# Two attentions of a float32 hybrid model: the first-pass scores of the next head group start one step earlier

## The edit

In both attentions, step `kt` now computes the first-pass tile that step `kt + 1` did, so that the last step of a group computes the first tile of the group after the next. The maxima lie in two halves by the parity of the group. The maxima of the next group are negated after step 2, and transposed and added right after step 3, ahead of `qk`. The set-up block computes the four maxima that the first step no longer does. In the causal attention `qk` projects group `hg + 3` where it projected `hg + 2`, and so the norm of the next batch, its transposition and the latent's norm are done earlier.

```diff
-LATENT_AT = {(1, 1): (0, 1), (1, 2): (1, 2), (1, 3): (2, 4), (2, 0): (4, 6), (2, 1): (6, 9)}
+LATENT_AT = {(1, 0): (0, 2), (1, 1): (2, 5), (1, 2): (5, 9)}
...
-    mx = sb("mx", [P, NT, HJ])
+    mx = sb("mx", [P, 2, NT, HJ])
...
-    tiles = range(NT)[::-1]
+    tiles = (0, 3, 2, 1)
     y_banks = c.banks[2:4]
-    turn_at = (1, 0)
+    turn_at = (0, 3)
...
             turn_max(pe, 0, 0, 1)
-            pe.wait_ge(A.free.s, A.released(0, "k", 1))
-            pe.wait_ge(D.free.s, D.released(0, "turn", 0))
+            pe.wait_ge(A.free.s, A.released(0, "k", 2))
+            for j in MAX_ORDER:
+                scores(pe, 0, 1, tiles[0], j)
+            pe.wait_ge(D.free.s, D.released(0, "max", 1, tiles[0], MAX_ORDER[-1]))
...
                     for kt in range(NT):
+                        group, tile = (hg + 1 + (kt + 1) // NT) % HG, tiles[(kt + 1) % NT]
                         scores_t(hg, kt, 0)
-                        if hg and kt == 0:
-                            pe.wait_ge(A.free.s, A.released(it, "k", after))
-                        scores(pe, it, after, tiles[kt], MAX_ORDER[0])
-                        scores(pe, it, after, tiles[kt], MAX_ORDER[1])
+                        if kt == NT - 1:
+                            pe.wait_ge(A.free.s, A.released(it, "k", group) if hg else A.all_free(it))
+                        scores(pe, it, group, tile, MAX_ORDER[0])
+                        scores(pe, it, group, tile, MAX_ORDER[1])
...
                         beside(hg, kt)
-                    if hg == 2:
+                        if kt == NT - 1:
+                            turn_max(pe, it, after, hg + 1)
+                    if hg == 1:
                         pe.wait_ge(c.xt_moved.s, c.xt_moved.at(it, 1))
-                    qk(pe, it, (hg + 2) % HG)
-                    turn_max(pe, it, after, hg + 1)
+                    qk(pe, it, (hg + 3) % HG)
                     values(hg, NT - 1)
...
                 for hg in range(HG):
                     after = (hg + 1) % HG
                     for kt in range(NT):
+                        group, tile = (hg + 1 + (kt + 1) // NT) % HG, tiles[(kt + 1) % NT]
                         for j in MAX_ORDER:
-                            maximum(dve, it, after, tiles[kt], j)
+                            maximum(dve, it, group, tile, j)
                         beside(hg, kt)
-                        for step in norm[:2]:
+                        if kt == NT - 2:
+                            negate_max(dve, it, after)
+                        if kt == NT - 1:
+                            put_max(dve, it, after)
+                        for step in norm[:3 if kt == 0 else 2]:
                             norm.pop(0)()
-                    negate_max(dve, it, after)
-                    put_max(dve, it, after)
...
# the first attention (its qk projected group hg + 3 before too)
+                        if kt == NT - 1:
+                            turn_max(pe, it, after, hg + 1)
                     qk(pe, it, (hg + 3) % HG)
-                    turn_max(pe, it, after, hg + 1)
                     values(hg, NT - 1)
```

More of the change, by code:

```diff
@@ L878, in maximum @@
             w.scratch[:, turn, 0:n], bank[:, 0:n], w.mask[:, T - n:T], 1.0, -3e38, ALU.add, ALU.max,
-            mx[:, qi, j:j + 1])
+            mx[:, hg % 2, qi, j:j + 1])
         ins.then_inc(D.free.s, 1)
@@ L883, in negate_max @@
         dve.wait_ge(D.free.s, D.released(it, "max", hg, tiles[-1], MAX_ORDER[-1]))
-        nc.vector.tensor_scalar(slots[:, :, :, 0], mx, -1.0, None, ALU.mult).then_inc(c.max_ready.s, 1)
+        nc.vector.tensor_scalar(slots[:, :, :, 0], mx[:, hg % 2], -1.0, None, ALU.mult).then_inc(c.max_ready.s, 1)
     def turn_max(pe, it, hg, k):
@@ L897, in put_max @@
         nc.vector.tensor_tensor(qs[:, hg, :], qs[:, hg, :], bank[:], ALU.add).then_inc(D.free.s, 1)
-    A.open(4)
-    D.open(w.first_uses + max_uses, whole=False)
+    A.open(6, whole=False)
+    D.open(w.first_uses + max_uses + HJ, whole=False)
     c.first_step.open(w.first_links)
@@ L914, in _ @@
             qk(pe, 0, 1)
+            qk(pe, 0, 2)
             pe.wait_ge(A.free.s, A.released(0, "k", 0))
@@ L927, in _ @@
             keep_qk(act, 0, 1)
+            keep_qk(act, 0, 2)
         @block.vector
@@ L941, in _ @@
             put_max(dve, 0, 0)
+            for j in MAX_ORDER:
+                maximum(dve, 0, 1, tiles[0], j)
         @block.gpsimd
@@ L1035, in beside @@
                         turn_xn(nc, c, pe, it)
-                    if (hg, kt) == (1, 1):
+                    if (hg, kt) == (1, 0):
                         pe.wait_ge(D.free.s, D.released(it, "xt", 1))
                         w.project_latent(pe, it)
-                    if (hg, kt) == (2, 2):
+                    if (hg, kt) == (1, NT - 1):
                         w.turn_latent(pe, it)
@@ L1057, in _ @@
                             values(hg, kt - 1)
-                        scores(pe, it, after, tiles[kt], MAX_ORDER[2])
+                        scores(pe, it, group, tile, MAX_ORDER[2])
                         scores_t(hg, kt, 1)
-                        scores(pe, it, after, tiles[kt], MAX_ORDER[3])
+                        scores(pe, it, group, tile, MAX_ORDER[3])
                         beside(hg, kt)
-                    if hg == 2:
+                        if kt == NT - 1:
+                            turn_max(pe, it, after, hg + 1)
+                    if hg == 1:
                         pe.wait_ge(c.xt_moved.s, c.xt_moved.at(it, 1))
-                    qk(pe, it, (hg + 2) % HG)
-                    turn_max(pe, it, after, hg + 1)
+                    qk(pe, it, (hg + 3) % HG)
                     values(hg, NT - 1)
@@ L1070, in _ @@
                 pe.wait_ge(D.free.s, D.released(it, "reciprocals", HG - 2))
-                pe.wait_ge(A.free.s, A.released(it, "k", 1))
+                pe.wait_ge(A.free.s, A.released(it, "k", 2))
                 for i in range(NT):
@@ L1079, in _ @@
                         mm.then_inc(c.y_full.s, 1)
-                pe.wait_ge(D.free.s, D.released(it, "turn", 0))
+                pe.wait_ge(D.free.s, D.released(it, "max", 1, tiles[0], MAX_ORDER[-1]))
             pe.wait_ge(c.y_free.s, c.y_free.at(B, 0))
@@ L1100, in _ @@
                                                  scale=0.25).then_inc(A.free.s, 2)
-                        if (hg, kt) == (2, 0):
+                        if (hg, kt) == (1, 0):
                             act.wait_ge(D.free.s, D.released(it, "xt", 1))
@@ L1104, in _ @@
                                 .then_inc(c.xt_moved.s, 1)
-                    keep_qk(act, it, (hg + 2) % HG)
+                    keep_qk(act, it, (hg + 3) % HG)
                     act.wait_ge(O.full.s, O.may_read(it))
@@ L1262, in maximum @@
         bank = D.read("max", hg, qi, j)
-        nc.vector.tensor_reduce(mx[:, qi, j:j + 1], bank[:], AX, ALU.max).then_inc(D.free.s, 1)
+        nc.vector.tensor_reduce(mx[:, hg % 2, qi, j:j + 1], bank[:], AX, ALU.max).then_inc(D.free.s, 1)
     def negate_max(dve, it, hg, ve):
         dve.wait_ge(D.free.s, D.released(it, "max", hg, NT - 1, MAX_ORDER[-1]))
-        ve.link(nc.vector.tensor_scalar(max_hi[:], mx, -1.0, None, ALU.mult))
+        ve.link(nc.vector.tensor_scalar(max_hi[:], mx[:, hg % 2], -1.0, None, ALU.mult))
         nc.vector.tensor_copy(slots[:, :, :, DH], max_hi.bitcast(F32))
-        nc.vector.scalar_tensor_tensor(out=slots[:, :, :, DH + 1], in0=mx, scalar=-1.0, in1=max_hi.bitcast(F32),
+        nc.vector.scalar_tensor_tensor(out=slots[:, :, :, DH + 1], in0=mx[:, hg % 2], scalar=-1.0, in1=max_hi.bitcast(F32),
                                        op0=ALU.mult, op1=ALU.subtract).then_inc(c.max_ready.s, 1)
@@ L1285, in full_attention @@
     A.open(6, whole=False)
-    D.open(max_uses, whole=False)
+    D.open(max_uses + HJ, whole=False)
     c.first_step.open(1)
@@ L1305, in _ @@
             turn_max(pe, 0, 0, 1)
+            pe.wait_ge(c.qk_parts.s, c.qk_parts.at(0, 2))
+            for j in MAX_ORDER:
+                scores(pe, 0, 1, 0, j)
             pe.wait_ge(A.free.s, A.released(0, "k", 2))
-            pe.wait_ge(D.free.s, D.released(0, "turn", 0))
+            pe.wait_ge(D.free.s, D.released(0, "max", 1, 0, MAX_ORDER[-1]))
         @block.scalar
@@ L1327, in _ @@
             put_max(dve, 0, 0)
+            for j in MAX_ORDER:
+                maximum(dve, 0, 1, 0, j)
         @block.gpsimd
@@ L1432, in _ @@
                     for kt in range(NT):
+                        ahead = ((hg + 1 + (kt + 1) // NT) % HG, (kt + 1) % NT)
                         scores_t(hg, kt, 0)
[L1434 to L1437, removed]
+                        if kt == NT - 1:
+                            pe.wait_ge(c.qk_parts.s, c.qk_parts.at(it, hg + 1))
+                        scores(pe, it, *ahead, MAX_ORDER[0])
+                        scores(pe, it, *ahead, MAX_ORDER[1])
                         if (hg, kt) == (0, 1):
@@ L1441, in _ @@
```

(18 more changed lines are left out.)

## What the kernel has to compute

```python
# layer 1: 16 heads of 16, no mask
att = einsum('bhqd,bhkd->bhqk', q, k) / sqrt(16)
out = einsum('bhqk,bhkd->bhqd', softmax(att), v)
y = out.transpose(0, 2, 1, 3).reshape(B, T, D) @ Wo.T
# layer 7: 16 heads of 16, causal, keys and values from a latent of 64
c_kv = layernorm(x @ Wd_kv.T) * gamma + beta
tmp = einsum('bshd,hdl->bhsl', x.reshape(B, S, H, DH), absorbed_k)
scores = einsum('bhsl,btl->bhst', tmp, c_kv) / sqrt(16)
attn = softmax(where(tril, scores, -inf))
ctx = einsum('bhst,bthd->bshd', attn, v_full)
out = ctx.reshape(B, S, 256) @ W_o.T
```

## Where the time went without the edit

| what | value |
|---|---|
| median of 3 runs | 2753.08 us (2749.47 to 2757.79) |
| the profiled execution: its time, its span | 2759.75 us, 2757.7 us |
| PE, DVE, ACT, POOL busy | 86%, 52%, 29%, 27% |
| mean granted TensorE clock | 0.913 |
| steady part of the first attention, of the causal one | about 50 to 395 us, 2325 to 2664 us |
| L1263, a first-pass maximum, first attention | 272 times, 685 ns each |
| PE busy in 240.00:280.00 | 39.46 of 40.00 us |
| PE busy in 2420.00:2460.00 | 37.42 of 40.00 us |

### One profiled run, no edit

One profiled execution on the slowest core, in us unless ns is written; L12 is line 12 of the kernel. 1 busy time (PEld: TensorE's weight loads), 2 busy tenths in 40 slices (PEclk: granted clock), 3 DMA queues, 4 the chain that ended last, 5 costly groups with the idle time before them and its releaser, 6 DMA issues. The chain is left out here.

```text
span 2757.7 us, 38736 instructions
## 1 busy us (share of the span) xinstructions
PE 2385.3 (86%) x13872; PEld 1667.5 (60%) x13872; DVE 1443.3 (52%) x4329; ACT 797.7 (29%) x1375; POOL 741.2 (27%) x927
## 2 busy tenths in 40 slices
PE   6999983968999999759489999999999766999985
PEld 3445443754656566547377888888888643545553
DVE  4576655337464747443454333333344565566566
ACT  3565552430101111234222222222232011333330
POOL 1111115224453545343211222222221100222220
PEclk9999995998999999869789999999999786999997
DMA  4940005231000000143300000000000000000000
GB/s 161 332 124 1 1 24 191 84 106 77 1 1 0 1 1 1 62 167 89 128 28 16 15 2 16 16 1 16 16 1 1 1 27 0 1 1 1 1 1 31
DMA packets 70473, 120.30 MB, mean 44 GB/s; under 512 B 4688, under 2 KB 61520, under 8 KB 68240
## 3 DMA queue, kind: packets, MB, share of 16 engines
q1 hardware_dynamic: 63472, 99.15, 11.3%
q0 software_dynamic: 6816, 18.69, 1.8%
HBM read 61.38 MB, written 56.44 MB: 43 GB/s over the span
## 5 line engine op out<-in xcount | busy, mean ns | idle before, releaser
L2072 PE MATMUL banks<-lin_parts 128*128 128x512 f32 x1152 | 306.5, 412 | 19.3 <-DVE lin_parts L2328 15.8
L2263 DVE TENSOR_TENSOR lin_rows<-banks,back 128x512 f32<-128x512 f32 x128 | 88.6, 692 | 390.8 <-PE banks L2085 390.7
L2072 PEld LDWEIGHTS banks<-lin_parts 128*128 128x128 f32 x1152 | 212.4, 193 | 76.0 <-issue 31.6
L1263 DVE TENSOR_REDUCE back<-banks 128x1 f32<-128x512 f32 x272 | 172.5, 685 | 80.2 <-PE banks L1257 78.5
L2393 POOL TENSOR_TENSOR lin_rows<-lin_rows,back 128x256 f32<-128x256 f32 x112 | 82.5, 736 | 454.8 <-ACT back L2226 453.3
L1866 POOL TENSOR_TENSOR lin<-lin 128x512 f32<-128x512 f32 x80 | 101.5, 1269 | 240.3 <-DVE lin L1803 240.3
L868 PE MATMUL banks<-back 32*128 32x128 f32 (+3 forms) x544 | 153.7, 497 | 13.3 <-DVE back L877 13.1
L1679 PE MATMUL banks<-xt,back 128*128 128x512 f32 x320 | 149.2, 610 | 9.9 <-PEq L417 9.9
L1480 ACT ACTIVATE back<-banks 128x1024 f32<-128x1024 f32 x128 | 128.8, 1033 | 66.5 <-PE banks L1372 66.5
L1780 ACT ACTIVATE lin<-banks 128x512 f32<-128x512 f32 x64 | 38.2, 597 | 344.0 <-PE banks L1728 205.8
L488 PE MATMUL banks<-moe_weights,moe_parts 128*128 x468 | 130.4, 415 | 0.5 <-DVE moe_parts L738 0.4
(11 more groups left out here) (318 smaller groups left out, 5244.8 us busy)
## 6 DMA issues: line engine op xcount, KB each, us to landing
sorted_rows<-empty_tile SPq DMA_DIRECT2D x16, 2064.0 KB, 19.6
moe<-ffn SPq DMA_DIRECT2D x16, 768.0 KB, 5.3
moe<-sorted_rows SPq DMA_DIRECT2D x78, 129.0 KB, 2.1
moe<-results SPq DMA_DIRECT2D x16, 512.0 KB, 4.9
back<-p_raw SPq DMA_DIRECT2D x8, 1024.0 KB, 5.2
lin_late<-p_late SPq DMA_DIRECT2D x2, 2048.0 KB, 9.3
back<-p SPq DMA_DIRECT2D x1, 3600.0 KB, 16.4
back<-p SPq DMA_DIRECT2D x2, 1792.0 KB, 8.3
```

Of the source, the lines that this page charges most:

```text
L1263: nc.vector.tensor_reduce(mx[:, qi, j:j + 1], bank[:], AX, ALU.max).then_inc(D.free.s, 1)
L2072: mm = nc.tensor.matmul(bank[:], wp[:, a, m, kd, r * P:(r + 1) * P], xp[:, b, x, kd, :], start=((a, x, kd) == (0, 0, 0)), stop=((a, x, kd) ...
```

## On the chip

Change in run time: +1.4%.

The changed kernel takes 2791.93 us, median of 4 runs (2790.20 to 2801.78), against 2754.67 us before in the same comparison: ratio 1.0145, 95% interval 1.0115 to 1.0174. It is 37 us slower, where 2760 us had been forecast.

A forecast was written before the change was run, and what follows sets the result against it. TensorE was taken to bound both attentions inside a step, another engine at borders of head groups. First attention 8 + 2, causal attention -5 + 2, so 7 us on 2753 gave 2760 us, between 2744 and 2772 us.

The forecast's parts named there:

- The term for packing the norms: Causal attention: norm work in fewer steps, beside maxima TensorE already waits for, costs 0.5 us a batch, 2 us.
- the sum: Both attentions: 8 + 2 - 5 + 2 = 7 us added to 2753 us, giving 2760 us.
- In the first attention ScalarE sets the pace at a border: First attention, head-group borders: transposition moves onto the chain feeding ScalarE, about 0.5 us at each of 16, 8 us.
- The set-up shows some 2 us for four more maxima: First attention's set-up: four added reductions of 0.69 us, of which some 2 us show.
- In the causal attention the wait for the added maxima, 4.9 us, goes away: Causal attention: TensorE's 12 waits for the added maxima, 4.9 us, vanish, minus 5 us.
- The strongest way to the other side: Transposition free at first attention's borders, causal attention also wins about 5 us weight-load idle: 2743 us; faster by over 0.3%: 0.22.

## Afterwards

### Why the prediction was wrong

The forecast was 2760 us, between 2744 and 2772 us; the changed kernel took 2791.93 us against 2754.67 us, ratio 1.0145. The main cause of the loss is that the change lengthens pauses of TensorE at two places, and that its granted clock falls to 1.2 GHz after some of them: its time at half speed in the two attentions went from 78 to 150 us. One place is the causal attention, where the norm work of the next batch and its latent is moved ahead of maxima whose PSUM banks TensorE needs. With that placement alone put into the kernel before, the kernel took 2770.91 us (ratio 1.0052), the causal attention 363.7 us instead of 349.0. The other is the first attention: with the change taken out of the causal attention the changed kernel took 2775.41 us (ratio 1.0066). The forecast had 10 us for the first attention and -3 us for the causal one; measured were 18 us for the first, and 13 us (traces) to 22 us (difference of the ratios) for the causal one.

Two steps failed. The term for packing the norms, 2 us, was mis-sized: it measured 14 us. And the sum priced every pause at its length: the clock had no term in it, and no reason was given for that.

Point by point:

- *In the first attention ScalarE sets the pace at a border, and moving the transposition ahead of the projection lengthens it by about 0.5 us, 16 borders by 8 us.* Right in the mechanism: from ScalarE's first copy to the second pass of the next step it is 3.87 us before and 3.88 us after, and a border grew from 17.88 to 18.27 us, 0.39 us. But only two of the four borders of a batch grew so, which makes 3 us in all and not 8. What failed is that nothing was put on the clock. TensorE's waits for ScalarE grew from 8.9 to 21.2 us, and behind some of them the clock fell. One extra activation of ScalarE among its copies, about 0.4 us a border and nothing else, made the kernel before 23 us slower (ratio 1.0085) and raised the time at half speed in this attention from 22 to 69 us. For the transposition itself, the first attention was changed alone, once with it behind the projection (2768.11 us, ratio 1.0035, 37 us at half speed) and once ahead of it (2775.41 us, 1.0066, 53 us): 0.31%, 8.5 us. That this is near the 8 us of the forecast is luck: by an estimate some 6 of it came with the clock, 16 us more at half speed at 0.37 us per us. This price is read from two groups of the changed kernel's first attention, 23.31 us with 13.6 us at half speed and 18.27 us without. The traces of the two orders, two with the transposition behind and three with it ahead, lie 8 to 19 us apart.
- *The set-up shows some 2 us for four more maxima.* Too small. With the early scores alone in the first attention, the transposition behind the projection, the kernel took 2768.11 us (ratio 1.0035), 10 us. The second addition of maxima came 3.8 us later behind the set-up, and 15 us more at half speed are about 6 us at the same price.
- *In the causal attention the wait for the added maxima, 4.9 us, goes away.* Right: it is gone from the waits, and it came back (4.7 us) when the transposition was put back. What it was worth is not shown: with it back, the causal attention took 364.8 us, and 362.0 us without.
- *Packing the norms costs 0.5 us a batch.* This is the step that failed by most. TensorE's wait for the maxima went from 12.1 to 22.6 us, with single waits of 1.47 and 2.01 us in group 1 of a batch; in the 10 us that hold the second, TensorE was busy 7.20 us, and at half speed throughout. The forecast sized the term from one wait of 0.37 us behind 1.40 us of norm statistics; in the wait of 1.47 us VectorE came to a tile's maxima 3.3 us after those of the tile before. It is the place that costs: with the nine steps of the latent's norm packed one step later, the last four of them behind the group's last maxima, the kernel before gave ratio 0.9991; with all of the norm work where the change has it, also that of the next batch, 1.0052. Leaving five of the nine steps out of the changed kernel brought the wait from 22.6 to 7.8 us and its causal attention from 362.0 to 340.2 us.
- *The strongest way to the other side, that moving the transposition is free, 2743 us.* It isn't: with the transposition back behind the projection in both attentions the changed kernel took 2781.43 us, and its first attention 368.4 instead of 387.4 us.

The Trainium skill, page TensorE: Matmul & The Clock Gate, section A second HAM failure mode: psum-queue depth-cycling, says that TensorE's short idle times between groups of matmuls, where it cycles through PSUM banks, can be enough to make its clock go back and forth between its two levels. This kernel's trace agrees: pauses of 0.46 and 0.66 us at a border were followed by 13.6 us at 1.2 GHz; the same border of the kernel before had one of 0.31 us, and no fall behind it. A single pause does not decide it, though: the same pair of pauses stands at eight borders of the changed kernel, and the step behind it was lengthened at three of them; and with the early scores alone 13.7 us at 1.2 GHz followed a pause of 0.32 us at 115 us, at one border and not at those like it in the later batches.

What stays open: why the clock fell at some borders and not at others like them. Over whole stages it goes with the pauses: TensorE waited 9 to 10 us for ScalarE in the first attention, and was at half speed for 22 to 38 us, in the kernels with the transposition behind the projection or the pauses filled; it was 19 to 21 us and 53 to 70 us with the transposition ahead or the extra activation. Of the causal attention's 22 us the placement of the norms alone gives 14 (0.52%), and as much as the traces show (363.7 us with it alone, 362.0 us in the changed kernel); the ratios are too wide to say whether anything is left for the early scores. Within this placement the norm of the next batch and the norm of its latent were not moved apart from each other, so what each costs isn't known. The extra activation's 0.85% is more than the transposition's 0.31%, with about the same waits for ScalarE, so the price of a pause may depend on where it falls; no run shows that.

### What to carry to other kernels

Price a pause of a nearly saturated TensorE by what the granted clock does after it, not by its length: here 0.4 us more at each of 16 borders cost 23 us, not 6. When work is moved along an in-order engine, ask what stands right behind it and who waits for that: on VectorE the nine small steps of a norm, four of them behind a group's last maxima, were free, and with all of the norm work a step or more earlier, ahead of maxima, they cost 14 us. And where a chain through another engine sets the pace, leave work in its shadow rather than put it on the part ahead of the chain.

### What the runs showed of the hardware

Small differences in TensorE's pauses were followed by large ones in its clock. Before the change it was busy 9.55 of 10 us at a border and kept 2.4 GHz; in the changed kernel it was busy 8.80 us there and then ran 13.6 us at 1.2 GHz. At half speed it lost 5.0 us in these 13.6, 0.37 us per us, where a stage that TensorE alone bounds would lose half. That other engines bound part of it is likely, but not shown.

Filling the pauses with 96 repeated matmuls in the first attention took the time at half speed from 70 to 38 us and gained nothing (ratio 1.0142 against 1.0145).

The clock also makes small changes hard to measure. The same code of the first attention took 381.6, 383.5 and 387.4 us in three kernels' traces, with 53 to 70 us at half speed. And the kernel with the packed latent spread over 2742.27 to 2765.45 us in ten runs, with 20 us at half speed in the causal attention of its profiled execution where the kernel before had 56 us.
